# Output product of the first attention layer from fp16 parts, placed behind the last turn

## The diff under test

`oT`, the rescaled attention output, is now scaled by 64 (through `rinvT`) and split: ScalarE writes the fp16 high part at the end of its frame, GpSimd the low part in the next frame. `wo` is split once by VectorE at the start. The output product becomes a split product of 12 fp16 matmuls in place of 8 fp32 matmuls, and it moves from behind scores(1) to behind the last turn (`turn_probs(p, q, 3)`) and the first value product (`values(0)`). VectorE's copy of that turn moves ahead of the sum `x1`. `oT` has one buffer in place of two. The diff, cut to its core:

```diff
@@ VectorE's set-up
             def split_first_layer():
                 v.wait_ge(setup_step, SPLIT_STEPS)
+                parts(wo_sb, wo_hi, wo_lo)
                 v.wait_ge(weights1_in, 5 * 16)
@@ GpSimd, frame
                 if has(-2):
+                    pool.wait_ge(oT_hi_ready.sem, oT_hi_ready.now(i - 1, g + 1))
+                    nc.gpsimd.tensor_tensor(oT_lo[:, :, :], oT[:, :, :], oT_hi[:, :, :], ALU.subtract)\
+                        .then_inc(oT_lo_ready.sem, 1)
                     inverse_root1(i - 1, g, var2_ready, rstd2_ready)
@@ ScalarE, frame
-                    nc.scalar.copy(rinvT[:, :, :], turned_sums).then_inc(rinvT_kept.sem, 1)
+                    nc.scalar.activation(rinvT[:, :, :], turned_sums, ACT.Copy, scale=SPLIT).then_inc(rinvT_kept.sem, 1)
...
                     keep_probs(i, g, 2, 1)
+                if has(-1):
+                    act.wait_ge(oT_ready.sem, oT_ready.now(p, q + 1))
+                    nc.scalar.copy(oT_hi[:, :, :], oT[:, :, :]).then_inc(oT_hi_ready.sem, 1)
@@ TensorE, frame
                 if has(0):
                     scores(1)
-                if has(-2):
-                    pe.wait_ge(oT_ready.sem, oT_ready.now(i - 1, g + 1))
-                    for t in range(NT):
-                        ins = product(work2(g)[:, t, :], lambda c: oT[g][:, c, t * P:t * P + P],
-                                      lambda c: wo_sb[:, c, :], KD)
-                    ins.then_inc(y_made.sem, 1)
...
                     values(0)
+                if has(-2):
+                    pe.wait_ge(setup_step, SPLIT_STEPS + 2)
+                    pe.wait_ge(oT_lo_ready.sem, oT_lo_ready.now(i - 1, g + 1))
+                    for t in range(NT):
+                        ins = split_product(work2(g)[:, t, :],
+                                            lambda a, c: (oT_hi, oT_lo)[a][:, c, t * P:t * P + P],
+                                            lambda b, c: (wo_hi, wo_lo)[b][:, c, :])
+                    ins.then_inc(y_made.sem, 1)
...
                 if has(0):
                     scores(2)
@@ VectorE, frame
+                if has(-1):
+                    keep_probs(p, q, 3)
                 if has(-2):
...
-                    nc.vector.scalar_tensor_tensor(out=x1[g][:, :, :], in0=work2(g), scalar=1.0,
+                    nc.vector.scalar_tensor_tensor(out=x1[g][:, :, :], in0=work2(g), scalar=SPLIT ** -2,
                                                    in1=x_keep[g][:, :, :], op0=ALU.mult, op1=ALU.add)\
                         .then_inc(x1_ready.sem, 1)
                     v.wait_ge(x1_ready.sem, x1_ready.now(i - 1, g + 1))
                     moments(link, g, x1[g], var2_ready.sem)
-                if has(-1):
-                    keep_probs(p, q, 3)
...
+                    if has(-2):
+                        v.wait_ge(oT_lo_ready.sem, oT_lo_ready.now(i - 1, g + 1))
-                    nc.vector.scalar_tensor_tensor(out=oT[q][:, :, :], in0=work2(q), scalar=0.0,
+                    nc.vector.scalar_tensor_tensor(out=oT[:, :, :], in0=work2(q), scalar=0.0,
                                                    in1=rinvT[:, :, :], op0=ALU.max, op1=ALU.mult).then_inc(oT_ready.sem, 1)
```

More of the change, by code:

```diff
@@ L89, in bass_gnn_ffn_stack @@
     M_CG, M_CAND, M_CAND_I, M_TOK, M_ZT, M_ROUTED, M_SUMMED, M_ZT2, M_W2 = (SINKHORN_ITERS + n for n in range(1, 10))
-    SPLIT_STEPS, W1_STEPS = 8, 11
+    SPLIT_STEPS, W1_STEPS = 8, 13
     XF = H1 * F1
@@ L200, in bass_gnn_ffn_stack @@
         rinvT = sb("rinvT", [P, KD, N])
-        oT = pair("oT", [P, KD, N])
+        oT = sb("oT", [P, KD, N])
+        oT_hi, oT_lo = (sb(s, [P, KD, N], F16) for s in ("oT_hi", "oT_lo"))
+        wo_hi, wo_lo = (sb(s, [P, KD, D], F16) for s in ("wo_hi", "wo_lo"))
         x1 = pair("x1", [P, NT, D])
@@ L320, in bass_gnn_ffn_stack @@
          z2T_lo_ready, var2_ready, rstd2_ready, qk_made, q_kept, qk_lo_kept, v_made, v_kept, o_made, rinv1_ready, rinv_spread, rinv_turned,
-         rinvT_kept, oT_ready, y_made, x1_ready, gates_made, gates_kept) = (event(s, 2) for s in (
+         rinvT_kept, oT_ready, oT_hi_ready, oT_lo_ready, y_made, x1_ready, gates_made, gates_kept) = (event(s, 2) for s in (
             "mask_ready", "z_ready", "z_turned", "zT_ready", "zT_lo_ready", "var_ready", "rstd_ready", "z2_ready",
             "z2_turned", "z2T_ready", "z2T_lo_ready", "var2_ready", "rstd2_ready", "qk_made", "q_kept", "qk_lo_kept", "v_made",
-            "v_kept", "o_made", "rinv1_ready", "rinv_spread", "rinv_turned", "rinvT_kept", "oT_ready", "y_made", "x1_ready", "gates_made",
+            "v_kept", "o_made", "rinv1_ready", "rinv_spread", "rinv_turned", "rinvT_kept", "oT_ready", "oT_hi_ready", "oT_lo_ready", "y_made", "x1_ready", "gates_made",
             "gates_kept"))
@@ L1014, in frame @@
                     scores(1)
-                if has(-2):
-                    pe.wait_ge(oT_ready.sem, oT_ready.now(i - 1, g + 1))
-                    for t in range(NT):
-                        ins = product(work2(g)[:, t, :], lambda c: oT[g][:, c, t * P:t * P + P],
-                                      lambda c: wo_sb[:, c, :], KD)
-                    ins.then_inc(y_made.sem, 1)
-                    if not has(-1):
-                        pe.wait_ge(rinvT_kept.sem, rinvT_kept.now(i - 1, g + 1))
-                        halves(1, 2)
                 if has(1):
@@ L1035, in frame @@
                     values(0)
+                if has(-2):
[6 more added lines that the diff above has]
+                    ins.then_inc(y_made.sem, 1)
+                    if not has(-1):
+                        pe.wait_ge(rinvT_kept.sem, rinvT_kept.now(i - 1, g + 1))
+                        halves(1, 2)
                 if has(0):
```

## What the kernel has to compute

```python
def _L0_gnn_ref(x, adj, Wq, Wk, Wv, Wo):
    q, k, v = heads(x @ Wq), heads(x @ Wk), heads(x @ Wv)
    scores = jnp.where(adj.astype(bool)[:, None], q @ k.T / sqrt_dk, -jnp.inf)
    out = softmax(scores) @ v                    # per head, then heads side by side
    return jax.nn.relu(out) @ Wo

x = x + _L0_gnn_ref(_layernorm(x), adj, Wq, Wk, Wv, Wo)
x = x + _L0_ffn_ref(_layernorm(x), ...)          # sinkhorn routing to experts
x = x + _L1_gnn_ref(adj, _layernorm(x), ...)
x = x + _L1_ffn_ref(_layernorm(x), ...)
```

## Where the time went without the edit

| what | value |
|---|---|
| median of three runs | 1512.45 us (1509.78 to 1512.55) |
| profiled execution | 1510.32 us, span 1508.5 us |
| PE (TensorE matmul) busy | 1429.6 us, 95% of the span |
| DVE (VectorE) busy | 1188.4 us, 79% |
| ACT (ScalarE) busy | 1088.7 us, 72% |
| POOL (GpSimd) busy | 484.1 us, 32% |
| first loop, 333.6 to 500 us: busy of 166.4 us | PE 166.40, DVE 146.16, ACT 142.01, POOL 41.33; granted clock 1.00 |
| one copy of a turn by VectorE (L1359, 128x512) | 0.69 us |
| end of ScalarE's v copy to TensorE's next weight load | 300.74 to 300.92 us, 0.18 us |

### Its profile

One profiled execution on the slowest core, in us unless ns is written; L12 is line 12 of the kernel. 1 busy time (PEld: TensorE's weight loads), 2 busy tenths in 40 slices (PEclk: granted clock), 3 DMA queues, 4 the chain that ended last, 5 costly groups with the idle time before them and its releaser, 6 DMA issues.

```text
span 1508.5 us, 35322 instructions
## 1 busy us (share of the span) xinstructions
PE 1429.6 (95%) x10966; PEld 995.6 (66%) x10966; DVE 1188.4 (79%) x4046; ACT 1088.7 (72%) x3183; POOL 484.1 (32%) x352
## 2 busy tenths in 40 slices
PE   5999999999999988998699999999999999999997
PEld 4777777777777754444566666666666666666663
DVE  6888888888888867832278888888888888888876
ACT  4788888888888853424777777777777777777761
POOL 2122222222222210234344535344353443534410
PEclk8999999999999999999699999999999999999999
DMA  3222222222222129658222222222222222222100
GB/s 119 69 84 72 76 83 83 76 83 83 76 71 86 54 80 325 190 147 258 86 71 85 63 84 84 71 84 69 84 75 79 78 76 84 69 78 84 50 15 21
DMA packets 108424, 136.05 MB, mean 90 GB/s; under 512 B 17202, under 2 KB 78546, under 8 KB 108116
## 3 DMA queue, kind: packets, MB, share of 16 engines
q1 hardware_dynamic: 85684, 109.27, 22.9%
q10 hardware_dynamic: 21984, 24.52, 5.3%
q0 software_dynamic: 704, 1.60, 0.3%
HBM read 91.68 MB, written 43.68 MB: 90 GB/s over the span
## 4 chain that ended last, share of the span: by engine, by line
PE 78%; DVE 13%; issue 4%; ACT 3%; POOL 1%; DMA 1%; DVEq 0%; ACTq 0%; POOLq 0%
PE big L1160 16%; PE work L914 12%; PE big L927 9%; PE big L914 8%; PE turn L982 7%; PE big L971 6%; PE work L995 4%; PE big L939 4%; DVE x L1680 3%; PE big L908 2%; PE turn L1176 2%; DVE acc L1654 2%; DVE z L1309 1%; DVE x L1676 1%; PE big L1005 1%
## 5 line engine op out<-in xcount | busy, mean ns | idle before, releaser
L1654 DVE SCALAR_TENSOR_TENSOR acc<-big,coef_low,acc 128x256 f32<-128x256 f32 x448 | 216.5, 483 | 48.0 <-PE big L1160 33.2
L726 ACT ACTIVATE probs<-masked,negmax 128x256 f32<-128x256 f32 x512 | 254.2, 508 | 0.0
L541 POOL TENSOR_TENSOR rstd<-var,minus_half 128x2 f32<-128x2 f32 x96 | 68.0, 708 | 405.2 <-DVE var L1305 405.2
L1378 DVE CUSTOM_DVE_ANT_0 masked<-big,mask_nm 128x256 f32<-128x256 f32 x512 | 185.9, 420 | 15.1 <-PE big L971 7.4
L667 POOL TENSOR_TENSOR wide_masked<-wide,mask_ds 128x1024 f32<-128x1024 f32 x64 | 184.5, 2903 | 22.5 <-POOL mask_ds L607 8.8
L1160 PE MATMUL big<-ew_hi,z_hi 128*128 128x512 f16 x512 | 152.9, 380 | 0.4 <-DVE acc L1654 0.3
L1160 PE MATMUL big<-ew_lo,z_hi 128*128 128x512 f16 x512 | 152.7, 380 | 0.0
L1160 PE MATMUL big<-ew_hi,z_lo 128*128 128x512 f16 x512 | 152.7, 380 | 0.0
L654 POOL TENSOR_TENSOR masked<-wide,mask_ds 128x512 f32<-128x512 f32 x32 | 40.7, 1273 | 344.2 <-ACT wide L874 344.2
L982 PE MATMUL turn<-ident,probs 128*128 128x128 f32 x1024 | 136.3, 276 | 1.7 <-ACT probsT L687 1.1
L809 ACT ACTIVATE probs<-probs,negmax 128x256 f32<-128x256 f32 x256 | 125.9, 493 | 1.1 <-ACT xl L701 1.0
(11 more groups left out here) (278 smaller groups left out, 3324.8 us busy)
## 6 DMA issues: line engine op xcount, KB each, us to landing
xl_dram<-xl ACTq DMA_DIRECT2D x24, 520.0 KB, 4.5
xl<-xl_dram SPq DMA_DIRECT2D x24, 520.0 KB, 3.6
wide<-asrc_dram SPq DMA_DIRECT2D x24, 512.0 KB, 4.0
x_in<-in_x_dram SPq DMA_DIRECT2D x32, 256.0 KB, 2.8
adj_in<-in_adj_dram SPq DMA_DIRECT2D x32, 256.0 KB, 3.0
x_keep<-in_x_dram SPq DMA_DIRECT2D x32, 256.0 KB, 2.9
x_dram<-x SPq DMA_DIRECT2D x32, 256.0 KB, 2.2
zt_dram<-z2T SPq DMA_DIRECT2D x32, 256.0 KB, 2.0
```

Source lines behind the costliest of these rows:

```text
L726: ins = nc.scalar.activation(probs[u % 2][:, k, :], masked[u % 2][:, k, :], ACT.Exp, bias=negmax[g][:, u, k:k + 1], scale=-1.0, accum_out= ...
L1378: ins = nc.vector.tensor_tensor_reduce(masked[u % 2][:, k, :], big4(0 if u == 0 else 1)[:, k, :], mask_nm[g][:, k % 2, :], -SPLIT ** -2, - ...
L1654: ins = nc.vector.scalar_tensor_tensor(out=acc[cg][:, t, :], in0=bank[t][:, b * D:b * D + D], scalar=coef_low[cg][:, t, 2 * two + b:2 * tw ...
```

## A guess before measuring

TensorE bounded every first-loop frame of about 16.45 us; after the change VectorE would close the loop. 0.1 us over 32 frames (3 us) plus about 1 us for splitting weights took 1512.5 to 1516.5 us, range 1505 to 1526.

## Timing with the edit

Change in run time: +1.0%.

The changed kernel takes 1525.86 us (median of four runs, 1523.53 to 1528.82) against 1512.26 us before. The medians differ by 13.6 us, 0.9%; the recorded ratio of the executions, which is not that of the medians, is 1.0101 with a 95% interval of 1.008 to 1.0121, so the loss is clear of noise. The profiled execution was the slowest of the four: 1528.82 us, with a span of 1526.8 us against 1508.5.

The account below looks back on a forecast made before the run.

Parts of the forecast that it names:

- the right sign: Whole kernel: slower by over 0.2% given chance 0.50, within 0.2% 0.26, faster by over 0.2% 0.24.
- The product itself: Output product on TensorE, first loop: twelve fp16 matmuls at 1.31 us replace eight fp32 at 1.92, 0.61 us less a frame.
- TensorE's order: Last turn waits for ScalarE's copy, starting at 304.3; product at 306.2; scores(2) gains only 0.1 to 0.25 us.
- The low part: GpSimd's subtract after ScalarE's high part: takes 1.0, perhaps 1.3 us, ends at 305.8 to 306.1, barely in time.
- VectorE's stretch closes the loop: Sum x1 must wait for the product, so z2 transposes come 0 to 0.2 us later and ScalarE's row shifts.
- Its size in a frame: VectorE's x1 0.7 us later, about 0.6 given back by moving the copy ahead: 0.1 us more a frame.
- The end of the loop: First loop's last frames counted like all others: 0.1 us more a frame, 32 times, 3 us.
- The set-up: Splitting the output weights adds two VectorE passes, about 1 us.

## Afterwards

### Why the forecast had the right sign and too small a size

The forecast was 1516.5 us, slower by 4; the kernel took 1525.86, slower by 13.6. The main cause, shown by runs, is the product's new place, VectorE's copy of the last turn moved with it. With the same fp16 product, its low part set to zeros so that nothing had to be converted, the kernel took 1494.46 us at the old place and 1526.23 at the new one, 31.8 us more; the kernel before took 1511.36 beside them. The fp32 product moved alone, without any fp16 part, took 1541.08.

The times of a frame below are means of 26 inner frames of the first loop; "the end" is the stretch from the 30th frame's copy of the reciprocal row sums by GpSimd to the all-reduce that follows the loop. The parts add up as follows:

| kernel | inner frame | end |
|---|---|---|
| before | 16.46 us | 43.9 us |
| fp16 product at the old place, nothing converted | 15.95 us | 42.4 us |
| the same at the new place | 16.74 us | 52.0 us |
| changed kernel, with its conversions | 16.69 us | 54.0 us |

- *The product itself.* It was said to cost TensorE 0.61 us less a frame. At the old place, with no conversions, the frame fell by 0.51 us, the twelve matmuls taking 1.42 us and not 1.31. At the new place nothing of it remains.
- *TensorE's order.* The forecast said that the last turn would run up against ScalarE's copy, that the product would start 5.3 us into the frame and that TensorE would gain only 0.1 to 0.25 us. The product started 313.41 - 308.12 = 5.29 us in; the turn came 0.11 us earlier than said and the stretch from it to the product was 0.14 us longer, so the close match is partly luck. What was not foreseen is a second wait: the transposes of z, for which nothing stands ahead any more, wait for VectorE's first row maximum (2.9 us in 9 waits between 333.6 and 500 us, beside 2.1 us in 9 for ScalarE's copy). With VectorE's stretch behind x1 shortened the frame was 16.37 us, so TensorE's gain over 16.46 was 0.09 us. That these two waits make up the 0.42 us between 16.37 and 15.95 is argued; no run took them away by themselves.
- *The low part.* It was said to be barely in time. GpSimd's subtract took 1.17 us, was done at 313.11, and the product started at 313.41. With the conversions taken out, the kernel took 1526.23 us, no less than with them, so in the inner frames this work does not set the time. The Trainium skill's "GPSIMD Engine Reference", section "Elementwise — side-by-side cycle accounting", gives about 2.6 cycles an element for this two-input form; that is about 1.1 us for 512 elements at its 1.2 GHz, an estimate with which the 1.17 us agree.
- *VectorE's stretch closes the loop.* The forecast said that the sum x1 would wait for the product, and that the transposes of its layer norm z2, and ScalarE's row of work behind them, would shift with it. This was the mechanism: with one statistics pass of 0.35 us left out behind x1, the frame fell from 16.69 to 16.37 us and the kernel to 1515.31.
- *Its size in a frame, the first step that failed.* Forecast: 0.7 us later by the wait for the product, 0.6 given back by moving the copy ahead of x1, 0.1 in all. Measured: 0.63 later, 0.40 given back, 0.23 a frame, or 6.0 us over 26 frames where 2.6 was said. The term that was too large is what the move gives back: from x1 to the third row maximum took 309.77 - 307.17 = 2.60 us with the copy between them, and takes 317.20 - 315.00 = 2.20 without. Before, the copy started 0.10 us after the start of the moments' last step (309.17 against 309.07) and left no gap behind it; now the row maximum starts 0.28 us after it (317.20 against 316.92). The copy had filled a gap that is now bare.
- *The end of the loop, the step that failed most.* "0.1 us more a frame, 32 times" took all frames for alike. In the last three, which open no further graph, there is little other work beside the product, so what was put ahead of it delays x1 and z2 at once. The end grew from 43.9 to 54.0 us, 10.1 us where the sum had less than half a microsecond. With the old order and the fp32 product in those three frames alone, it took 44.7 us, and the kernel 1517.84 us: 6.5 us over the kernel before, in place of 13.6.
- *The set-up.* Splitting the output weights was put at 1 us, without a row for it. The two passes took 1.2 us of VectorE's time (28.85 to 30.03). At the fourth frame the profiled execution was 4.4 us behind; the kernel with the old order in its last frames, the same code up to there, was only 1.9 us behind, so part of it changes from run to run.

By the table, the 10.1 us at the end are 1.5 us gained by the fp16 product, 9.6 us lost by its place and 2.0 us lost by the conversions. How much of the 9.6 goes through TensorE's lower granted clock there, which a run did not part from the place, is open.

### What to carry to other kernels

Making an instruction cheaper and moving it are two changes: price them apart, since here one was worth -0.5 us a frame and the other +0.8. When the engine that sets the frame is relieved or reordered, follow the moved result to its first reader and on to the next round of the loop, and count the gaps that neighbouring work used to fill. Sum the first and last frames of a pipelined loop separately: where the other stages have run out, any delay in the order shows in full.

### What the runs showed of the hardware

Twelve fp16 matmuls of 128x256 took 1.42 us in the chain where eight fp32 ones took 1.92, or 0.12 against 0.24 us each; at the same place a product in three fp16 parts beat one fp32 product here, 15.95 against 16.46 us a frame.

At the end of the loop of the changed kernel TensorE's granted clock was 1.00 from 540 to 552 us, 0.80 from 552 to 565 and 0.66 from 565 to 576, a mean between the levels of 1.2 and 2.4 GHz, and the twelve matmuls took 2.44 us there. In the kernel before it stayed at 1.00 from 526 to 570 us. TensorE's busy share does not tell the two apart: from 546 to 556 us it was 7.74 of 10 us before, at 1.00, and 7.40 of 10 us in the changed kernel, at 0.85. What brought the clock down is not shown.
